# Two products of patch pooling moved from the expert stage to the attention loop of layer 1, and all loops unrolled

### What does this kernel compute?

```python
h = rmsnorm(embeds, g_res) @ W_in.T + b_in          # embeds = layernorm(x)
h_patch = rmsnorm(ctx, g_init)[..., :256]
boundary_mask[:, cumsum(patch_lens) - 1] = 1
s = scan(s * a + u)                                 # constant decay: one product with a 256x256 matrix
plug = clip(cumsum(boundary_mask) - 1, 0, 255)
x = x + h + s[plug]                                 # the choice of rows: one product with a 0/1 matrix
```

### What does the change do?

The experts keep the patch statistics: they write the clipped positions of all sequences to `plug_all` and the normalised patches to `depool_all`, both on chip. The 0/1 matrix is built by GpSimd in layer 1. TensorE does the state product after the scores of head group 1 and the choosing product after those of group 2, into bank 3 of each half; ScalarE copies both out, and GpSimd adds the bias. Every `Fori` over pairs, in all three stages and on all engines, becomes a Python loop.

```diff
# experts: tensor
-                        if j == 3:
-
-                            pe.wait_ge(*dp_done(b, 0))
...
-                for b in B:
-
-                    h = b[1]
-                    pe.wait_ge(*u_r(b))
-                    pe.wait_ge(*h_r(b))
-                    for t in range(TB):
-                        for q in range(t + 1):
-                            last = pe.matmul(bank[h][3][:, t * D:(t + 1) * D], decayT[:, q, t * P:(t + 1) * P], u[h][:, q, :],
-                                             start=(q == 0), stop=(q == t))
-                    last.then_inc(st_psum.sem, 1)
...
-                for b in B:
-
-                    h = b[1]
-                    pe.wait_ge(*st_r(b))
-                    pe.wait_ge(*pick_r(b))
-                    for t in range(TB):
-                        for q in range(TB):
-                            last = pe.matmul(bank[h][3][:, t * D:(t + 1) * D], pick[h][:, q, t * P:(t + 1) * P], state[h][:, q, :],
-                                             start=(q == 0), stop=(q == TB - 1))
-                    last.then_inc(dp_psum.sem, 1)
# experts: vector (pick and the sum with b_in go as well)
+                    dve.tensor_scalar(plug_all[:, bass.ds(b[0] * 2 + h, 1), :].rearrange("p a s -> p (a s)"), bank[h][3][:, 0:S], -1.0, 0.0,
+                                      ALU.add, ALU.max).then_inc(plug_r.sem, 1)
...
+                        u = g["depool_all"][:, bass.ds(tile_of(b) + t, 1), :].rearrange("p a d -> p (a d)")
# layer1: gpsimd
+                    h = b[1]
+                    pool.wait_ge(*rope_r(b))
+                    for t in range(TB):
+                        pool.tensor_scalar(pick[h][:, t, :], g["plug_all"][:, b[0] * 2 + h, :], g["place"][:, t:t + 1], None,
+                                           ALU.is_equal).then_inc(pick_r.sem, 1)
+                for b in B:
+                    own = depool[:, bass.ds(tile_of(b), TB), :]
+                    pool.wait_ge(*dp_r(b))
+                    pool.tensor_tensor(own, own, g["b_in"][:, :].unsqueeze(1).broadcast_to([P, TB, D]), ALU.add).then_inc(dpb_r.sem, 1)
# layer1: scalar, in the attention steps
+                        c = steps[n_step - 1][0]
+                        if steps[n_step - 1][1] == 1:
+                            copy(state[c[1]][:, :, :].rearrange("p t n -> p (t n)"), bank[c[1]][3][:, :], st_r.sem, st_psum(c))
+                        if steps[n_step - 1][1] == 2:
+                            copy(depool[:, bass.ds(tile_of(c), TB), :].rearrange("p t n -> p (t n)"), bank[c[1]][3][:, :], dp_r.sem, dp_psum(c))
# layer1: tensor
+                        if gr in (1, 2):
+                            pe.wait_ge(*(st_r if gr == 1 else dp_r)(b))
...
+                def patch_states(b):
+
+                    h = b[1]
+                    pe.wait_ge(*av_r(b, 1))
+                    for t in range(TB):
+                        for q in range(t + 1):
+                            u = depool[:, bass.ds(tile_of(b) + q, 1), :].rearrange("p a d -> p (a d)")
+                            last = pe.matmul(bank[h][3][:, t * D:(t + 1) * D], g["decayT"][:, q, t * P:(t + 1) * P], u,
+                                             start=(q == 0), stop=(q == t))
+                    last.then_inc(st_psum.sem, 1)
+
+                def picked_states(b):
+
+                    h = b[1]
+                    pe.wait_ge(*av_r(b, 2))
+                    pe.wait_ge(*st_r(b))
+                    pe.wait_ge(*pick_r(b))
+                    for t in range(TB):
+                        for q in range(TB):
+                            last = pe.matmul(bank[h][3][:, t * D:(t + 1) * D], pick[h][:, q, t * P:(t + 1) * P], state[h][:, q, :],
+                                             start=(q == 0), stop=(q == TB - 1))
+                    last.then_inc(dp_psum.sem, 1)
...
                     if gr < NG - 1:
                         scores(b, gr + 1)
+                    if gr == 1:
+                        patch_states(b)
+                    if gr == 2:
+                        picked_states(b)
# all loops, for example layer1 on TensorE
-            with pe.Fori(0, PAIRS - 1) as i:
+            for i in range(0, PAIRS - 1):
                 body(i, False)
             body(PAIRS - 1, True)
```

More of the change, by code:

```diff
@@ L130, in decoder @@
             g[name] = sb("l1_" + name, shape)
+        g["decayT"], g["place"] = sb("decayT", [P, TB, S]), sb("place", [P, TB])
+        g["plug_all"] = sb("plug_all", [P, NB, S], BF16)
         g["s_l1"] = sem("layer1_constants_loaded")
@@ L391, in _ @@
                 load_masks(h, h)
-            with sp.Fori(0, PAIRS - 1) as i:
+            for i in range(0, PAIRS - 1):
                 for h in range(2):
@@ L494, in _ @@
             body(0, True, False)
-            with pool.Fori(1, PAIRS - 1) as i:
+            for i in range(1, PAIRS - 1):
                 body(i, False, False)
@@ L584, in _ @@
                 act.dma_start(out, src_ap).then_inc(g["s_l1"], 16)
-            with act.Fori(1, PAIRS - 1) as i:
+            for i in range(1, PAIRS - 1):
                 body(i, False)
@@ L841, in _ @@
             pe.wait_ge(s_cast, 2)
-            with pe.Fori(1, PAIRS - 1) as i:
+            for i in range(1, PAIRS - 1):
                 body(i, False, False)
@@ L1092, in _ @@
             body(0, True, False)
-            with dve.Fori(1, PAIRS - 1) as i:
+            for i in range(1, PAIRS - 1):
                 body(i, False, False)
@@ L1125, in experts @@
         hid, outr = sb2("hid", [P, FT, CAP]), sb2("outr", [P, len(SLOTS), D])
-        decayT, upto = sb("decayT", [P, TB, S]), sb("upto", [P, TB, S])
+        decayT, place, plug_all = g["decayT"], g["place"], g["plug_all"]
+        upto = sb("upto", [P, TB, S])
         uptob, ones = sb("uptob", [P, TB, S], BF16), sb("ones", [P, P])
-        place, zero = sb("place", [P, TB]), sb("zero", [P, S])
+        zero = sb("zero", [P, S])
         g_init, mhalf = sb("g_init", [P, D]), sb("mhalf_m", [P, TB])
@@ L1135, in experts @@
         edge = sb2("edge", [P, TB, P], BF16)
-        plug, pick = sb2("plug", [P, S]), sb2("pick", [P, TB, S])
         ssum, msq, rrms = sb2("ssum", [P, TB]), sb2("msq", [P, TB]), sb2("rrms", [P, TB])
-        u, state = sb2("u", [P, TB, D]), sb2("state", [P, TB, D])
         s_const, s_set, s_cast = sem("experts_constants_loaded"), sem("m_memsets_done"), sem("m_cast")
@@ L1150, in experts @@
         ends_r, hit_r, edge_r = sig("ends_r", 4), sig("hit_r", TB), sig("edge_r", TB + 1)
-        cs_psum, plug_r, pick_r = sig("edge_count_psum", 1), sig("plug_r", 1), sig("pick_r", TB)
-        st_psum, st_r, dp_psum = sig("state_psum", 1), sig("state_r", 1), sig("depool_psum", 1)
-        dp_done = HalfSignal([sem(f"depool_r{h}") for h in range(2)], 1, 1)
+        cs_psum, plug_r = sig("edge_count_psum", 1), sig("plug_r", 1)
         n_const = 16 * 3
@@ L1178, in _ @@
                 sp.sem_inc(out_sent.sems[h], out_sent.first)
-                sp.sem_inc(dp_done.sems[h], dp_done.first)
                 load_rows(h, h)
@@ L1218, in power @@
                 pool.tensor_tensor(rrms[b[1]][:, :], msq[b[1]][:, :], mhalf[:, :], ALU.pow).then_inc(rr_r.sem, 1)
-            with pool.Fori(0, PAIRS - 1) as i:
+            for i in range(0, PAIRS - 1):
                 B = [(i, 0), (i, 1)]
@@ L1240, in _ @@
             act.activation(uptob[:, :, :], upto[:, :, :], ACT.Copy).then_inc(s_cast, 1)
-            with act.Fori(0, PAIRS) as i:
+            for i in range(0, PAIRS):
                 B = [(i, 0), (i, 1)]
@@ L1252, in _ @@
                         act.activation(hid[h][:, j, :], bank[h][j % 4][:, 0:CAP], ACT.Gelu, bias=b1[h][:, j:j + 1]).then_inc(h_r.sems[h], 1)
-                for b in B:
-                    act.wait_ge(*st_psum(b))
-                    act.activation(state[b[1]][:, :, :].rearrange("p t d -> p (t d)"), bank[b[1]][3][:, :], ACT.Copy).then_inc(st_r.sem, 1)
         @block.tensor
         def _(pe):
-            with pe.Fori(0, PAIRS) as i:
+            for i in range(0, PAIRS):
                 B = [(i, 0), (i, 1)]
@@ L1311, in _ @@
                             pe.wait_ge(*w2_in(b))
+                            pe.wait_ge(*h_r(b))
                         for j in range(FT):
@@ L1332, in _ @@
             dve.wait_ge(g["s_l1"], g["n_l1"])
-            with dve.Fori(0, PAIRS) as i:
+            for i in range(0, PAIRS):
                 B = [(i, 0), (i, 1)]
@@ L1375, in _ @@
                     for t in range(TB):
-                        dve.scalar_tensor_tensor(u[h][:, t, :], patch[h][:, t, 0:D], rrms[h][:, t:t + 1], g_init[:, :],
+                        u = g["depool_all"][:, bass.ds(tile_of(b) + t, 1), :].rearrange("p a d -> p (a d)")
+                        dve.scalar_tensor_tensor(u, patch[h][:, t, 0:D], rrms[h][:, t:t + 1], g_init[:, :],
                                                  ALU.mult, ALU.mult).then_inc(u_r.sem, 1)
@@ L1384, in _ @@
```

(14 more changed lines are left out.)

### What does the profiler show before the change?

The page is one execution under the profiler, slowest core; times in us unless marked ns, Lnnn a source line. Parts: engine busy times, 40 slices in busy tenths (PEclk is TensorE's granted clock), DMA queues, the critical chain, the costliest instruction groups (busy, mean ns, idle before and its releaser), DMA issues. The chain is left out here.

```text
span 1186.6 us, 20991 instructions
## 1 busy us (share of the span) xinstructions
PE 966.7 (81%) x7288; PEld 729.3 (61%) x7288; DVE 768.8 (65%) x2913; ACT 466.3 (39%) x1269; POOL 170.6 (14%) x238
## 2 busy tenths in 40 slices
PE   2988988988977519999993877888779877897778
PEld 1767766766765507777772655756558555775557
DVE  1457687686777403414234798669967698679955
ACT  0234334324324114133220455535536355446535
POOL 3010131131131031001002300102010200100010
PEclk9989989997996759999997988988899887998889
DMA  9011311030000044453601100001000100000000
GB/s 319 6 40 53 122 46 37 0 115 18 1 7 7 1 144 147 124 187 96 195 11 48 37 2 2 1 20 37 2 1 1 56 2 1 1 19 2 2 1 18
DMA packets 42283, 57.13 MB, mean 48 GB/s; under 512 B 7186, under 2 KB 35393, under 8 KB 41936
## 3 DMA queue, kind: packets, MB, share of 16 engines
q1 hardware_dynamic: 28624, 31.78, 8.4%
q0 software_dynamic: 5248, 14.69, 4.0%
q10 hardware_dynamic: 8320, 9.48, 2.4%
HBM read 45.97 MB, written 11.53 MB: 48 GB/s over the span
## 5 line engine op out<-in xcount | busy, mean ns | idle before, releaser
L1806 PE MATMUL bank<-xnT_b,l_expert_w 128*128 128x256 f32 x512 | 114.7, 381 | 3.7 <-ACT xnT_b L1579 3.7
L1806 PEld LDWEIGHTS bank<-xnT_b,l_expert_w 128*128 128x128 f32 x512 | 95.8, 190 | 16.9 <-ACT xnT_b L1579 4.7
L1762 PE MATMUL bank<-identf,kept 128*128 128x128 f32 x384 | 73.0, 354 | 25.1 <-DVE kept L1932 25.1
L562 ACT ACTIVATE probs<-bank,nmax 128x256 f32<-128x256 f32 x128 | 59.5, 473 | 82.5 <-DVE nmax L1024 82.5
L1313 PE MATMUL bank<-w,hid 128*128 128x256 f32 (+1 forms) x384 | 85.5, 381 | 0.0
L1616 ACT ACTIVATE exps<-bank,nmax_b 128x256 f32<-128x256 f32 (+7 forms) x256 | 72.9, 397 | 25.6 <-DVE shared L1919 25.5
L1762 PEld LDWEIGHTS bank<-identf,kept 128*128 128x128 f32 x384 | 58.8, 182 | 36.6 <-DVE kept L1932 36.0
L1313 PEld LDWEIGHTS bank<-w,hid 128*128 128x128 f32 (+1 forms) x384 | 65.2, 172 | 19.4 <-issue 4.2
L1579 ACT ACTIVATE shared<-bank 128x512 f32<-128x512 f32 x96 | 55.3, 597 | 53.6 <-PE bank L1762 53.6
L1252 ACT ACTIVATE hid<-bank,b 128x320 f32<-128x320 f32 x64 | 33.7, 527 | 106.2 <-PE bank L1294 106.2
L1932 DVE SCALAR_TENSOR_TENSOR kept<-bank,top,exps 128x256 f32<-128x256 f32 (+7 forms) x256 | 73.1, 364 | 3.6 <-ACT exps L1616 3.6
(11 more groups left out here) (240 smaller groups left out, 1969.3 us busy)
## 6 DMA issues: line engine op xcount, KB each, us to landing
w<-in_L_ffn_w SPq DMA_DIRECT2D x16, 1024.0 KB, 7.5
src<-in_ctxT SPq DMA_DIRECT2D x8, 512.0 KB, 3.4
patch<-in_ctx POOLq DMA_DIRECT2D x8, 512.0 KB, 5.9
slots<-zeros POOLq DMA_DIRECT2D x8, 320.0 KB, 9.2
l_expert_w<-in_L_ffn_expert_wT ACTq DMA_DIRECT2D x1, 2048.0 KB, 10.8
rows<-slots SPq DMA_DIRECT2D x8, 256.0 KB, 5.9
expert_rows<-outr SPq DMA_DIRECT2D x8, 256.0 KB, 2.2
y_dram<-y SPq DMA_DIRECT2D x8, 256.0 KB, 2.4
```

What stands on the lines that cost most here:

```text
L562: act.activation(probs[h][:, j, :], bank[h][j // 2][:, (j % 2) * S:(j % 2 + 1) * S], ACT.Exp, bias=nmax[h][:, ch, j:j + 1], scale=XD ** -0 ...
L1762: last = pe.transpose(bank[h][q][:, n * P:(n + 1) * P], kept[h][:, o:o + P], identf[:, :])
L1806: last = pe.matmul(bank[h][e % 3][:, o * S:(o + 1) * S], g["expert_w"][:, k, e * D + o * P:e * D + (o + 1) * P], xnT[h][:, k * S:(k + 1) * ...
```

### How fast was the old version?

| | |
|---|---|
| median of 3 runs | 1183.3 us (1183.19 to 1185.46) |
| profiled execution, its own time | 1188.28 us |
| its span in the trace | 1186.6 us |
| TensorE, VectorE, ScalarE, GpSimd busy | 966.7, 768.8, 466.3, 170.6 us |
| mean granted TensorE clock | 0.898 |
| experts' matmuls, first to last | 438.22 to 634.64 us |

### What happened to the run time?

The kernel now needs 2.5% less time.

The changed kernel took 1155.3 us (median of 5 runs, 1148.34 to 1159.49) against 1183.3 us (5 runs): a ratio of 0.9752, with a 95% interval of 0.9715 to 0.979. That is 28 us, and it lies inside the forecast range. In a second session the same kernel took 1151.6 us against 1185.2 us, a ratio of 0.9717 (0.9683 to 0.975).

A forecast was written before the change was run, and what follows sets the result against it. The prediction took TensorE to bound the expert stage and VectorE the attention steps. It summed 21 (experts) + 9 (layer 1 turns) + 3 (layer 0) - 3 (delays) = 30 us, giving 1153 us, range 1144 to 1166.

The forecast's parts named there:

- The expert stage (forecast 21 us): Expert stage, bound by TensorE: 6.47 us less in each of four pairs, 25.9 us, leaving 21 us after allowances.
- 1 us for the bias sum and the turn: Expert stage: 1 us given back in each of three pairs, since the choosing product covered VectorE's last bias sum and the turn.
- The last pair lost 2 us: End of the expert stage: rows must still be stored before layer 1 starts, so about 2 us of gain is lost.
- The experts' turns show no gap, so nothing there: Turns between expert pairs: no gap seen on TensorE, so unrolling was given no gain in the expert stage.
- The products in the attention steps (forecast 3 us lost): Layer 1 attention steps, bound by VectorE: the 6.47 us fit TensorE's idle 15 us; small delays charged 0.75 us per pair.
- The rival, in which TensorE at half clock sets the pace: Attention steps: products don't hide, 12.9 us per pair come back, 52 us against 33 gained, about 1202 us; chance of slower 0.04.
- The turns of layer 1 (forecast 9 us): Layer 1: unrolling removes two jumps, worth about 9 us; 133.7 us behind a jump against 129.3 into the written-out pair.
- Layer 0 (forecast 3 us): Layer 0 jumps once between its pairs; unrolling that jump was estimated to gain 3 us.

### Why was the prediction right?

**The main cause.** The expert stage is bound by TensorE, which was busy all the time from one pair to the next (47.45 of 47.45 us, VectorE 16.21); two products left it, and its span fell from 202.15 to 180.50 us, 21.65 us, while their new place costs nothing: layer 1 takes 539.77 us with the added work and 539.75 us without it. Of the 21.65 us, 14.7 came with the move alone (187.46 us) and 7.0 only when the loops were unrolled as well. VectorE's comparison and bias sum left the stage together with the products, and no run separates the two; that TensorE had no gap speaks for the products. The other part comes from unrolling layer 1: its two jumps cost 9.5 us (134.24 and 134.77 us from pair to pair before, 129.76 and 129.77 us after). Together that is 31 us; measured were 28.0 us in one session and 33.5 us in another. Neither half of the change does it alone: against 1185.17 us before, unrolling everything but leaving the products took 1170.35 us, moving the products but keeping the loops 1172.57 us, both together 1151.62 us in the same session.

**The expert stage (forecast 21 us): right in size.** Moving 6.47 us of busy time per pair off the path kept 5.50 us at a turn between pairs; the forecast allowed 1 us for the bias sum and the turn. The 0.97 us that are missing are 0.56 us of waiting for VectorE's last bias sum and 0.3 us by which the forecast's sum counted overlapping busy times twice. The last pair lost 2 us to what stands between the last matmul and layer 1, as forecast: from the end of the experts' last matmul to the issue that opens layer 1 it is 606.73 - 599.01 = 7.72 us, before 640.37 - 634.64 = 5.73 us.

**"The experts' turns show no gap, so nothing there": this step failed.** The forecast gave unrolling nothing in the expert stage. The turns showed no gap because the choosing product, 3.72 us, was still running on TensorE at the place of the jump. With the products moved and the loops kept, a pair took 44.20 us instead of 41.95: 0.5 us more idle time and a first product at a granted clock of 0.51. Three such turns make 6.8 us, and the stage took 187.46 us instead of 180.50. So a third of the gain that the forecast put down to the move needed the unrolling as well. The sum was not hurt, because both were done; that is luck in this step.

**The products in the attention steps (forecast 3 us lost): nothing lost.** The change put them beside VectorE's search for the largest scores, and TensorE's idle time there took all of it. VectorE was busy 20.00 us in 20 with the products and without them, at 16.32 and 14.83 us of TensorE. With patch pooling left out altogether the kernel took 1153.71 us, no less than the 1151.62 us of the changed kernel in the same session. The rival, in which TensorE at half clock sets the pace, didn't come about; the granted clock in that stretch was 1.00 with the products and 0.91 without them.

**The turns of layer 1 (forecast 9 us): 9.5 us.** The forecast compared a pair behind a jump with the last pair, which is written out and has no jump before it, and that was the right reading. The gain at the first jump, 4.5 us, is about 3.06 us of issue and 3.0 us of projections that ran slower behind the idle time, less 1.7 us that the clock takes back a little later; at the second jump it is 5.0 us. The Trainium skill, page "Runtime: NRT & Kernel Launch", section "Instruction fetch mechanics", says that a taken branch breaks the sequential prefetch and that a target outside the window has to be fetched before execution goes on. The traces agree: at each of the six jumps of layer 1 that were traced, 3.05 to 3.22 us of issue, the DMA queue for instructions moved one packet of 0.02 MB within the first 0.6 us of the idle time. At the same turns of the changed kernel, without the jump, it moved none, and none around the experts' three turns in the kernel with the products moved and the loops kept, where a jump costs 0.5 us. The profile doesn't name the engine that a packet is for.

**Layer 0 (forecast 3 us): nothing.** The forecast gave no row for its 3 us. The kernel before with layer 0 unrolled took 1186.26 us against 1185.73 us, a ratio of 1.0016 (0.9997 to 1.0036). The jump there, between the second and the third pair, costs 0.2 us: from the output product of one pair to the target projection of the next it is 246.98 - 205.85 = 41.13 us before and 242.69 - 201.76 = 40.93 us after.

**Why the profiled spans differ by 40 us.** Layer 0 ends 12 us earlier in the profiled execution of after, and most of that isn't the change. The first pair of layer 0 is written out in both kernels, and it took 3.3 us less all the same (48.00 against 44.68 us from its target projection to its output product). Timeline of TensorE, before and after, at the same place of that pair:

```profile
80.90 1.91 PE L768 MATMUL bank<-xk,xq 32*128 32x256 f32 x8
82.74 3.78 PE L626 MATMUL bank<-src,src_w 128*128 128x256 f32 x8
```

```profile
81.01 1.02 PE L770 MATMUL bank<-xk,xq 32*128 32x256 f32 x8
81.96 2.00 PE L628 MATMUL bank<-src,src_w 128*128 128x256 f32 x8
```

The matmuls are the same and follow the same idle time (1.5 us); in one execution they run at half pace, in the other at full. Another 5.4 us lie in the third pair (53.81 us at a granted clock of 0.81 against 48.41 at 0.93, from its target projection to its output product). The loop doesn't decide that either: the moved kernel with its loops kept took 48.45 us there, and the kernel before with layer 0 unrolled had such a slow pair as its second (53.67 us at 0.81). What decides it from run to run is not shown here, and some 3 us of the 12 stay unexplained. The Trainium skill, page "TensorE: Matmul & The Clock Gate", Part 1, calls the number of slow matmuls at a kernel's start run-variable; whether that covers a fall of the clock 80 us into the kernel, no run here shows. Whether layer 0's loops shift the odds a little can't be excluded by the traces, of which the three with loops all end layer 0 later; by the timed runs of the kernel before, unrolling layer 0 gains at most 0.03% (the lower end of its ratio is 0.9997).

### What carries over to other kernels?

Work whose inputs are ready early belongs where its engine idles: a product moved from a stage bound by TensorE into one bound by VectorE was paid in full by idle time here, and the windows of both stages told so beforehand. A stage without gaps can hide costs behind its last instruction, so when work is taken from the end of a loop body, ask what ran beside it (a jump, another engine's last sum): that becomes the new wait. A gap before matmuls can be charged twice, once as idle time and once as the lower clock behind it, as at the jumps of layer 1 (3.06 us idle, then a clock of 0.70); and before a difference between two traces is explained, look for a stretch that the change doesn't touch and see how much that differs.

### What did the runs show of the hardware?

- A jump back in layer 1 cost TensorE 3.05 to 3.22 us of idle issue at six jumps, and the 16 matmuls behind it took 8.71 to 10.07 instead of 7.11 us; in the experts the jump adds 0.5 us of idle time, and in layer 0 0.2 us in all. The price of a jump differs here from loop to loop by more than a factor of ten.
- One packet of 0.02 MB on the DMA queue for instructions falls into the first 0.6 us of each of the six long jumps; none falls around the experts' turns or layer 0's.
- In the attention steps 28 more matmuls in a pair raised TensorE's busy time by 2.6 us only (109.51 against 106.95 us), with the granted clock at 0.96 instead of 0.92.
- GpSimd's comparison that builds the 0/1 matrix, 128x256 from bf16 to f32, took 945 ns, and its product of 128x256 f32 668 ns; VectorE did the same comparison from f32 in 350 ns. GpSimd's 25 us of it and of the bias sums cost nothing: layer 1 took 539.77 us with them and 539.75 us without.
